# Node sums of a graph layer: other parts, more sums in the written-out end, and centring and scaling on GpSimd

**Trace summary.** How to read it: one execution, slowest core, us unless ns; L and a number is a source line. 1 busy time by engine, 2 the same in 40 slices (tenths; PEclk the granted TensorE clock), 3 DMA queues, 4 the chain that set the end, 5 groups by cost and what they waited for, 6 DMA issues and landing times.

```text
span 2118.6 us, 52813 instructions
## 1 busy us (share of the span) xinstructions
PE 1782.8 (84%) x15778; PEld 1438.0 (68%) x15778; DVE 1452.6 (69%) x3453; ACT 949.2 (45%) x3771; POOL 1560.0 (74%) x1598
## 2 busy tenths in 40 slices
PE   6877777778878887887899999898998999998764
PEld 4655455556666666676788787677886788877764
DVE  6855555566666666666687786677876788777757
ACT  3744444444444444444344444544443444454325
POOL 4777777777777777777777777777777777777744
PEclk9988888889999999998899899999998999999978
DMA  7543433634444444444555555356676455454343
GB/s 195 128 108 98 112 96 96 164 108 126 124 127 117 120 125 121 133 103 128 129 152 154 139 153 132 81 160 154 168 180 146 129 147 148 117 136 122 95 113 81
DMA packets 318276, 273.62 MB, mean 129 GB/s; under 512 B 122460, under 2 KB 267279, under 8 KB 318139
## 3 DMA queue, kind: packets, MB, share of 16 engines
q1 hardware_dynamic: 251555, 210.32, 39.7%
q0 software_dynamic: 50048, 52.95, 7.8%
q10 hardware_dynamic: 16536, 8.68, 1.6%
HBM read 186.66 MB, written 85.11 MB: 128 GB/s over the span
## 4 chain that ended last, share of the span: by engine, by line
POOL 43%; PE 30%; issue 16%; DMA 4%; DVE 2%; SPq 2%; ACT 2%; POOLq 0%; DVEq 0%; ACTq 0%
POOL scattered_rows L609 42%; PE bank L776 9%; PE bank L710 4%; PE bank L727 3%; DMA scattered_rows<-rows,slot 3%; PE bank L720 3%; PE bank L693 2%; PE bank L677 2%; PE bank L701 2%; PE bank L708 1%; PE bank L674 1%; PE bank L691 1%; PE bank L797 1%; PE bank L675 1%; DMA win<-in_x 1%
## 5 line engine op out<-in xcount | busy, mean ns | idle before, releaser
L609 POOL DMA_INDIRECT scattered_rows<-rows,slot x1564 | 1521.8, 973 | 500.0 <-issue 465.6
L1136 DVE TENSOR_REDUCE slot<-bank 128x4 uint32<-128x396 f32 x391 | 221.0, 565 | 431.8 <-DMA scattered_rows<-rows,slot 397.0
L776 PEld LDWEIGHTS bank<-back_all,index_f 128*128 128x128 f32 x3528 | 437.0, 197 | 21.5 <-issue 12.8
L776 PE MATMUL bank<-back_all,index_f 128*128 128x65 f32 x3528 | 431.9, 276 | 10.3 <-DVE acc L1185 10.3
L870 ACT ACTIVATE rows<-rows 128x64 f32<-128x64 f32 x1564 | 411.6, 337 | 0.1
L887 ACT COPY edT<-bank 128x256 f32<-128x256 f32 x391 | 143.9, 368 | 565.2 <-PE bank L701 562.9
L879 ACT COPY xg<-bank 128x256 f32<-128x256 f32 x391 | 145.9, 373 | 490.8 <-PE bank L720 470.5
L674 PE MATMUL bank<-hot,drop_own 128*128 128x396 bf16 x391 | 139.8, 358 | 216.5 <-DVE slot L1136 215.6
L710 PE MATMUL bank<-W2d,h 128*128 128x128 f32 x1564 | 303.5, 321 | 0.0
L727 PE MATMUL bank<-edT,W1d 128*128 128x256 f32 x782 | 281.3, 443 | 3.9 <-ACT edT L887 3.9
L1175 DVE TENSOR_TENSOR index_f<-bank,back_all 128x1024 f32<-128x1024 f32 (+3 forms) x245 | 271.9, 1110 | 0.1
(11 more groups left out here) (124 smaller groups left out, 2610.0 us busy)
## 6 DMA issues: line engine op xcount, KB each, us to landing
ed<-in_edge_attr SPq DMA_DIRECT2D x390, 128.0 KB
rel_all<-relative_dst SPq DMA_DIRECT2D x194, 256.0 KB
back_all<-scattered_rows SPq DMA_DIRECT2D x98, 264.0 KB
scattered_rows<-rows,slot POOLq DMA_INDIRECT x1564
back_all<-scattered_rows SPq DMA_DIRECT2D x49, 330.0 KB
win<-in_x SPq DMA_DIRECT2D x391, 32.0 KB
back_all<-scattered_rows SPq DMA_DIRECT2D x49, 198.0 KB
back_all<-scattered_rows SPq DMA_DIRECT2D x49, 132.0 KB
```

Source lines behind the costliest of these rows:

```text
L609: nc.gpsimd.indirect_dma_start(out=rows_dram[:, :], out_offset=bass.IndirectOffsetOnAxis(ap=slot[:, v, j:j + 1], axis=0), in_=rows[:, v, j ...
L776: m = pe.matmul(psSums[un.half][:, b * ACC:(b + 1) * ACC], pick0[un.c][:, un.pick, b * CAP[un.c] + k, :], back0[un.c][:, un.v, b, k, 0:ACC ...
L1136: nc.vector.tensor_reduce(slot[:, u, :], psRank[:, 0:J * NBK].rearrange("p (j b) -> p j b", j=J), AX.X, ALU.max).then_inc(slot_ready, 1)
```

**Timings so far.**

- device time, median of 3 runs: 2118.19 us (2116.37 to 2119.28)
- the profiled execution, its time: 2120.65 us
- the profiled execution, its span: 2118.6 us
- busy: TensorE: 1782.8 us (84%)
- busy: VectorE: 1452.6 us (69%)
- busy: ScalarE: 949.2 us (45%)
- busy: GpSimd: 1560.0 us (74%)
- scatters on GpSimd (L609): x1564, 1521.8 us busy, 973 ns each
- share of the scatters in the chain of waits: 42%

**Task.**

```python
def reference(x, src, dst, edge_attr_64, W1, b1, W2, b2, linear_coef):
    hidden = tanh(edge_attr_64 @ W1 + b1) @ W2 + b2      # 200000 x 64
    msg = x[dst] * hidden
    attn = exp(msg @ linear_coef)                        # 200000 x 1
    num = segment_sum(msg * attn, src, 12500)
    den = segment_sum(attn, src, 12500)                  # broadcast over features
    y = x + where(den > 0, num / den, num)
    return (y - mean(y)) / sqrt(var(y) + 1e-5)           # over the features
```

**Change tried.** The parts get other lengths and capacities: 100, 104, 80, 56, 35 and 16 steps with 5, 5, 4, 3, 2 and 1 tiles per block, instead of 80, 104, 80, 56, 36 and 35 steps with 4, 5, 4, 3, 2 and 2 tiles. `UNITS` and `LOOPS` are set to it. 42 of the 49 units of the fifth part are summed in the written-out end instead of 14 behind the steps in the form of units; the end now has 24 groups of the fifth part ahead of the 28 of the sixth. Squares are taken by ScalarE from the row that is not centred, with the mean as bias, for all stretches. GpSimd writes the centred rows to another buffer (`z`) and, for the first six stretches, scales them too, one stretch late; VectorE did that scaling before. The stores of finished stretches follow the next stretch's squares on ScalarE.

The diff, cut:

```diff
-STARTS = (0, 80, 184, 264, 320, 356)
+STARTS = (0, 100, 204, 284, 340, 375)
 PARTS = len(STARTS)
-CAP = (4, 5, 4, 3, 2, 2)
-FULL = (304, 432, 304, 208, 112, 112)
-RINGS = (4, 6, 8, 8, 12)
-PICKS = (4, 3, 4, 5, 8)
-UNITS = {11: ((0, 4, 0, 16),), 22: ((0, 5, 0, 16),), 24: ((1, 6, 0, 16),), 32: ((1, 1, 0, 16),),
-         34: ((2, 9, 0, 16),), 39: ((2, 4, 0, 16),), 40: ((2, 4, 0, 10),),
-         41: ((3, 11, 0, 16),), 42: ((3, 11, 0, 16),), 43: ((3, 11, 0, 16),), 44: ((3, 11, 0, 16),),
-         45: ((3, 5, 0, 5), (4, 3, 11, 16)), 46: ((4, 11, 0, 16),), 47: ((4, 11, 0, 16),), 48: ((4, 10, 0, 14),)}
-AT_END = 14
-LOOPS = {2: (8, None, 0, ((1, 12),)), 12: (10, 0, 4, ((2, 9),)), 25: (7, 1, 6, ((3, 12),)), 35: (4, 2, 8, ((4, 20), (5, 20)))}
-LOOP_AT = (4, 6, 9, 0, 0)
+CAP = (5, 5, 4, 3, 2, 1)
+FULL = (400, 432, 304, 208, 112, 32)
+RINGS = (6, 6, 8, 8, 12)
+PICKS = (3, 3, 4, 5, 8)
+UNITS = {13: ((0, 3, 8, 16),), 14: ((0, 6, 0, 16),), 21: ((0, 4, 0, 11),), 26: ((1, 3, 8, 16),), 27: ((1, 6, 0, 16),), 34: ((1, 4, 0, 11),),
+         36: ((2, 4, 8, 16),), 37: ((2, 7, 0, 16),), 41: ((2, 7, 0, 16),), 42: ((2, 7, 0, 16),),
+         43: ((3, 6, 8, 16),), 44: ((3, 11, 0, 16),), 45: ((3, 11, 0, 16),), 46: ((3, 11, 0, 16),), 47: ((3, 10, 0, 14),),
+         48: ((4, 7, 4, 14),)}
+AT_END = 42
+LOOPS = {2: (10, None, 0, ((1, 9),)), 15: (6, 0, 6, ((2, 15),)), 28: (6, 1, 6, ((3, 14),)), 38: (3, 2, 8, ((4, 28), (5, 28)))}
+LOOP_AT = (9, 9, 11, 0, 0)
...
-    TAIL = (PARTS - 1) * NU
+    TAIL = (PARTS - 1) * NU - AT_END
     CLEARS = (7,) + tuple(next(n for n, _, _, cl in LOOPS.values() if c in dict(cl)) + 1 for c in range(1, PARTS))
 
-    SUBS = [(7 * g + a, n) for g in range(NF) for a, n in ((0, 4), (4, 3))]
-    FINISH = [(14 * f, 14, 4 * f + 3) for f in range(6)] + [(84, 7, 25), (91, 4, 26), (95, 3, 27)]
+    SUBS = [(c, b + a, n) for c, first in ((PARTS - 2, NB - 2 * AT_END), (PARTS - 1, 0)) for b in range(first, NB, 7) for a, n in ((0, 4), (4, 3))]
+    LATE = 2 * AT_END // 7 * 2
+    FINISH = [(14 * f, 14, LATE + 4 * f + 3) for f in range(6)] + [(84, 7, LATE + 25), (91, 4, LATE + 26), (95, 3, LATE + 27)]
...
+        z = [t[:, first:first + 14 * D].rearrange("p (b f) -> p b f", b=14) for t, first in ((rows_flat, 0), (rows_flat, 14 * D), (ed_flat, 0))]
...
-            for o in range(NU - AT_END, NU):
-                put(still_unit(PARTS - 2, o))
...
-            for u in range(UNROLL):
-                sp.wait_ge(scattered[u], 16 * J * len(range(u, NG, UNROLL)))
-            C = CAP[-1] * P
-            for k, (b, n) in enumerate(SUBS):
+            for k, (c, b, n) in enumerate(SUBS):
+                C = CAP[c] * P
+                if k == LATE:
+                    for u in range(UNROLL):
+                        sp.wait_ge(scattered[u], 16 * J * len(range(u, NG, UNROLL)))
                 if k >= TR:
                     sp.wait_ge(sum_made, TAIL + k - TR + 1)
-                sp.dma_start(back1[:, k % TR, 0:n, :, :],
-                             rows_dram[PART[-1] + b * C:PART[-1] + (b + n) * C, :].rearrange("(b p k) f -> p b k f", b=n, k=CAP[-1])).then_inc(back1_in[k % TR], 16)
+                sp.dma_start(back1(k), rows_dram[PART[c] + b * C:PART[c] + (b + n) * C, :].rearrange("(b p k) f -> p b k f", b=n, k=CAP[c])).then_inc(back1_in[k % TR], 16)
...
+                def stretch(f):
+                    b, n, _ = FINISH[f]
+                    pool.wait_ge(rstd_ready, f + len(FINISH) * again + 1)
+                    pool.wait_ge(y_centred, f + SHARED * again + 1)
+                    nc.gpsimd.tensor_tensor(result(f)[:, 0:n, :], result(f)[:, 0:n, :], var[:, place(f), 0:n, :].to_broadcast([P, n, D]), ALU.mult).then_inc(z_scaled, 1)
+
                 for f, (b, n, _) in enumerate(FINISH[:SHARED]):
                     q = place(f)
                     m = f + SHARED * again
                     pool.wait_ge(den_ready, f + len(FINISH) * again + 1)
                     if f >= YR or again:
-                        pool.wait_ge(out_done[q], 16 * outs_before(f, again))
+                        pool.wait_ge(y_squared, f - YR + len(FINISH) * again + 1)
                     nc.gpsimd.tensor_tensor(y[q][:, 0:n, :], acc[:, b:b + n, 0:D], den[:, q, 0:n, :].to_broadcast([P, n, D]), ALU.mult).then_inc(y_scaled, 1)
                     pool.wait_ge(y_scaled, m + 1)
                     nc.gpsimd.tensor_tensor(y[q][:, 0:n, :], y[q][:, 0:n, :], xres[:, b:b + n, :], ALU.add).then_inc(y_added, 1)
+                    if f > 0:
+                        stretch(f - 1)
                     pool.wait_ge(mean_ready, f + len(FINISH) * again + 1)
-                    nc.gpsimd.tensor_tensor(y[q][:, 0:n, :], y[q][:, 0:n, :], mean[:, q, 0:n, :].to_broadcast([P, n, D]), ALU.add).then_inc(y_centred, 1)
+                    if f >= ZR or again:
+                        pool.wait_ge(out_done[out_place(f)], 16 * outs_before(f, again))
+                    nc.gpsimd.tensor_tensor(result(f)[:, 0:n, :], y[q][:, 0:n, :], mean[:, q, 0:n, :].to_broadcast([P, n, D]), ALU.add).then_inc(y_centred, 1)
...
-                if f < SHARED:
-                    act.wait_ge(y_centred, f + SHARED * again + 1)
-                    for k in range(n):
-                        m = nc.scalar.activation(sq[:, k, :], y[q][:, k, :], ACT.Square, accum_out=var[:, q, k, :])
-                else:
-                    act.wait_ge(mean_ready, turn)
-                    for k in range(n):
-                        m = nc.scalar.activation(sq[:, k, :], y[q][:, k, :], ACT.Square, bias=mean[:, q, k, :], accum_out=var[:, q, k, :])
+                act.wait_ge(mean_ready, turn)
+                for k in range(n):
+                    m = nc.scalar.activation(sq[:, k, :], y[q][:, k, :], ACT.Square, bias=mean[:, q, k, :], accum_out=var[:, q, k, :])
                 m.then_inc(y_squared, 1)
...
-                        if f > 0 and k == FINISH[f][2] + 5:
-                            send(f - 1, again)
                     finish(f, again)
-                    if f > 0 and (again or FINISH[f][2] + 5 > len(SUBS)):
+                    if f > 0:
                         send(f - 1, again)
...
-                dve.wait_ge(rstd_ready, m + 1)
-                if f < SHARED:
-                    nc.vector.tensor_tensor(y[q][:, 0:n, :], y[q][:, 0:n, :], var[:, q, 0:n, :].to_broadcast([P, n, D]), ALU.mult).then_inc(y_ready, 1)
-                else:
+                if f == SHARED - 1:
+                    dve.wait_ge(rstd_ready, m + 1)
+                    dve.wait_ge(y_centred, f + SHARED * again + 1)
+                    nc.vector.tensor_tensor(result(f)[:, 0:n, :], result(f)[:, 0:n, :], var[:, q, 0:n, :].to_broadcast([P, n, D]), ALU.mult).then_inc(y_ready, 1)
+                if f >= SHARED:
+                    dve.wait_ge(rstd_ready, m + 1)
                     for k in range(n):
                         i = nc.vector.tensor_scalar(y[q][:, k, :], y[q][:, k, :], mean[:, q, k, :], var[:, q, k, :], ALU.add, ALU.mult)
                     i.then_inc(y_ready, 1)
```

More of the change, by code:

```diff
@@ L74, in node_sums_kernel @@
     NU = NB // 2
-    TAIL = (PARTS - 1) * NU
+    TAIL = (PARTS - 1) * NU - AT_END
     CLEARS = (7,) + tuple(next(n for n, _, _, cl in LOOPS.values() if c in dict(cl)) + 1 for c in range(1, PARTS))
-    SUBS = [(7 * g + a, n) for g in range(NF) for a, n in ((0, 4), (4, 3))]
-    FINISH = [(14 * f, 14, 4 * f + 3) for f in range(6)] + [(84, 7, 25), (91, 4, 26), (95, 3, 27)]
+    SUBS = [(c, b + a, n) for c, first in ((PARTS - 2, NB - 2 * AT_END), (PARTS - 1, 0)) for b in range(first, NB, 7) for a, n in ((0, 4), (4, 3))]
+    LATE = 2 * AT_END // 7 * 2
+    FINISH = [(14 * f, 14, LATE + 4 * f + 3) for f in range(6)] + [(84, 7, LATE + 25), (91, 4, LATE + 26), (95, 3, LATE + 27)]
     SHARED = 7
     YR = 4
+    ZR = 3
     ZP = 32
@@ L193, in node_sums_kernel, with back1, pick1 @@
         pick0 = [table_f[:, 0:PICKS[c] * 2 * CAP[c] * P].rearrange("p (u k n) -> p u k n", u=PICKS[c], k=2 * CAP[c]) for c in range(PARTS - 1)]
-        back1 = table_i[:, 0:TR * 4 * CAP[-1] * ROW].rearrange("p (u b k f) -> p u b k f", u=TR, b=4, k=CAP[-1])
-        pick1 = table_f[:, 0:TP * 4 * CAP[-1] * P].rearrange("p (u k n) -> p u k n", u=TP, k=4 * CAP[-1])
+        def back1(k):
+            c, b, n = SUBS[k]
+            first = k % TR * 4 * CAP[-2] * ROW
+            return table_i[:, first:first + n * CAP[c] * ROW].rearrange("p (b k f) -> p b k f", b=n, k=CAP[c])
+        def pick1(k):
+            c, b, n = SUBS[k]
+            first = k % TP * 4 * CAP[-2] * P
+            return table_f[:, first:first + n * CAP[c] * P].rearrange("p (k n) -> p k n", n=P)
         fix = sb("fix", [P, YR + 2, 14, 1])
@@ L200, in node_sums_kernel @@
              for first, n in ((0, 14), (14, 14), (28, 14), (42, 14), (56, 4), (60, 3))]
+        rows_flat = rows[:, :, :, :].rearrange("p u j f -> p (u j f)")
+        ed_flat = ed[:, :, :].rearrange("p u f -> p (u f)")
```

(55 more changed lines are left out.)

**Effect.** New time over old: 1.0058, so slower.

The changed kernel takes 2130.63 us (median of 5 runs, 2129.03 to 2137.46); the kernel before takes 2118.44 us (5 runs, 2116.37 to 2120.73). The ratio is 1.0058, with a 95% interval of 1.0045 to 1.0071: 12.2 us slower, where 8.9 us less was forecast.

A forecast was written before the change was run, and what follows sets the result against it. GpSimd was taken as the limit: its scatters until 2024.85, then its 7.5 us of work per stretch. First scaling +5, six stretches -12, end -1.5 gave -8.5 us, so 2109.5 us, range 2101 to 2117.

The forecast's parts named there:

- the pace that was to pay for this: Finishing stretches behind the last step: 7.5 us apart instead of 9.47, so six stretches save 12 us.
- the first scaling would come 5 us later: Behind the last step: GpSimd's first scaling moves from 2043.5 to about 2048.5, as one-tile groups begin near 2040.
- a stretch would take 7.5 us instead of 9.47: Finishing: GpSimd's 1.69 + 2.09 + 1.69 + 1.69 us and small gaps make 7.5 us; six stretches save 12 us.
- the end behind the seventh stretch would lose 1.5 us: After the seventh stretch: the 18.3 us to the end lose the centring, about 1.5 us.
- the scatters would end as before: Steps: GpSimd's 1564 scatters, 1.27 us apart, still end at 2024.85; the schedule nowhere asks more tiles per eight steps.
- The feared case: Last four rounds: TensorE, with 50 more tiles, falls behind; scatters end 12 us late, giving 2122 us; slower overall had 0.07.
- forecast 5 - 12 - 1.5 = -8.5 us: Whole kernel: first scaling 5 us later, six stretches save 12 us, the end loses 1.5 us; 2109.5 us predicted.

**Why the prediction was wrong.**

The main cause of the measured outcome: in the changed kernel the written-out end behind the last scatter takes 101.9 us instead of 93.8, because it begins later and nothing of the pace that was to pay for this came. TensorE has 43.3 us of the fifth part's sums to make before it can begin with the last part, whose first group so starts 17.9 us behind the last scatter instead of 5.8. With half of those sums left out (they are missing from that kernel's output) the kernel took 2116.34 us instead of 2130.63. The other part of the loss, about 4 us, is scatters that end later.

**That the first scaling would come 5 us later: right, in part by luck.** It comes 24.38 instead of 18.65 us behind the last scatter, 5.7 us later. The estimate took the pitch of 3.49 us for seven blocks from rows of TensorE at full clock, and the changed kernel keeps it: its groups of 16 records begin at 2044.63 and 2048.12. But the fifth part's groups began 25.4 us ahead of the last scatter's end, where the forecast had 26.9 (2024.85 - 1998), and lasted 43.3 us instead of 41.9. The last part's first 14 blocks made up for both: from its first group to the scaling it took 6.5 us (2058.11 - 2051.61) instead of the forecast 8.5. With the new parts and the old finishing the distance was 23.95 us.

**That a stretch would take 7.5 us instead of 9.47: wrong, and this is the step that failed.** The forecast added up GpSimd's four operations, saw that VectorE loses half its picks and a scaling, and made the busiest engine the limit. But a stretch is a ring of waits, and when the operations that the change removes left the one ring, another, hardly shorter one set the pace:

- Before, the ring went mean (VectorE), centring (GpSimd), squares, square root, copy (ScalarE), turning (TensorE), addition, scaling, mean (VectorE), 9.52 us in all. GpSimd's 3.38 us of idle were its wait in this ring, not spare room.
- A second ring ran beside it, through ScalarE and TensorE alone: copy, squares, square root, copy, turning, two groups of sums, copy. In the kernel before ScalarE waited only 0.99 us in it for the centring. It alone sets about 8.5 us for a stretch (an estimate, 9.52 - 0.99). In the changed kernel half the tiles could take 1.5 us from it, with the groups in 1.04 and 0.82 instead of 1.91 and 1.48 us, and longer squares add 1.2 us: about 8.2 us by this estimate, so 7.5 us was out of reach even at the full clock.
- With the new parts alone and the old finishing, the interval was 9.42 us: half the picks and half the tiles together were worth 0.05 us. VectorE's amount of work was not the limit.
- With the new finishing alone and the old parts, it was 10.88 us: the centring and a 1.09 us scaling left the first ring, and a stretch became longer.
- What made it longer is read from the chain of waits. Fourteen squares with the mean as bias take 4.66 us of the chain, without a bias 3.46 us. And ScalarE, free of the centring, now waits for its own copy of the next group, which TensorE delivers late: its groups of 8 and 6 records take 1.92 and 1.49 us there, at a mean granted clock of 0.66, while the same groups took 1.04 and 0.82 us in the dense stretch at 2051 us. The second ring is 10.33 us from start to start in the changed kernel, about 2 us over that estimate. The lower clock accounts for most of it: 1.55 us in the two groups alone. With half of the fifth part's sums left out it was 9.35 us once, when its first group took 0.95 us of the chain, and 10.33 us the next time, when that group took 1.71 us.
- With squares of the centred rows, and the rest of the change kept, the middle intervals fell to between 9.3 and 9.5 us, but the time stayed at 2130.93 us, since the seventh stretch had its squares wait for GpSimd's scaling and centring and gave 3.2 us back.

The Trainium skill's page "ScalarE: Activation LUTs", section "What ACT_TABLE_LOAD costs", says that each pointer operand of an ACTIVATE, such as a bias with one value per partition, adds about 93 ns. An estimate from that page's figure is 1.3 us more for 14 squares. The trace agrees: a square takes 0.33 us with the bias and 0.24 us without, and 14 of them take 4.66 and 3.46 us of the chain, 1.2 us apart.

**That the end behind the seventh stretch would lose 1.5 us: wrong.** It takes 19.3 instead of 18.3 us. The work in it is as long as before: VectorE's last operation ends 12.6 us behind the stretch's scaling, 12.5 before. The centring is off the path, and the squares of the seventh stretch begin 4.9 instead of 5.9 us behind its scaling. But they are longer, and the store of the sixth, which waits for GpSimd's scaling, stands ahead of the eighth's squares on ScalarE, so that these begin 8.2 us behind the seventh's scaling in both kernels. The other 1.0 us lies behind the last store's issue. It is there with the new parts and the old finishing too (19.3 us), and its cause stays open.

**That the scatters would end as before: right in the middle, wrong at the start.** The feared case, TensorE with 50 more tiles in the last four rounds falling behind, did not come: from 110 us to the last scatter no interval is more than 0.15 us over 1.274 us. But in the first 110 us the gaps between scatters add up to 12 to 18 us in four profiles of kernels with the new parts and their clearing, and to 8 to 10 us in two with the old ones. One part of this was tested: clearing 240 instead of 208 rows of each block in the kernel before cost about 4 us (ratio 1.0018, 1.0007 to 1.0028). Undoing just this in the changed kernel brought nothing measurable (2130.57 us). What delays its start in full stays open; the start was not looked at for the forecast, which was its second mistake.

By size: forecast 5 - 12 - 1.5 = -8.5 us; in the profiles 5.7 + 1.4 + 1.0 = +8.1 us, and about 4 us for the scatters. The interval of the stretches alone makes 13.4 us of the 21 us between forecast and result.

**What to carry to other kernels.**

Where several engines hand a tile round in a ring and each is only half busy, don't sum an engine's work: write down the ring with its durations, once with the operations that go and once with those that come, and look for the next ring that closes when the first one shortens. An engine's idle time in such a ring can be its place in it and no room for more work. How long the next ring is can be read beforehand from the slack in it, here the 0.99 us that ScalarE waited for the centring. And work shifted behind a stage is free only up to the idle time there: the fifth part's groups began 25.4 us ahead of the end of the scatters (2033.73 - 2008.33) and lasted 43.3 us (2051.61 - 2008.33), and what stood over pushed the last part out.

**What the runs showed of the hardware.**

Half the matmuls took as long as all of them: with one tile per block a four-block group took 1.92 us behind 3.3 us of idle, and with two tiles 1.91 us behind 1.4 us of idle. The granted clock goes with it: in the 40 us that begin 10 us behind the first scaling it was 0.64 in the changed kernel, 0.73 with the new parts alone, 0.83 with the new finishing alone and 0.96 in the kernel before. The clock's two levels are 2.4 and 1.2 GHz, and the factor of two between them is what the halved work should have gained. With the new parts alone, TensorE had less work in a ring of nearly the same length (9.42 against 9.47 us), and its granted clock was lower.

VectorE was held by GpSimd's new scaling. The small operation that turns a sum into a mean took 0.82 us in the changed kernel, where it took 0.17 us before:

```profile
2092.10 1.03 DVE L1283 TENSOR_REDUCE mean<-back_all 128x14 f32<-128x896 f32 x1
2093.17 0.82 DVE L1285 TENSOR_SCALAR mean<-mean 128x14 f32<-128x14 f32 x1
```

It ends at 2093.99, and GpSimd's scaling, begun at 2092.27, ends at 2093.96. The next small operation on 14 columns, at 2094.88, took 0.90 us and so ends within 0.03 us of GpSimd's centring (2095.75). The reduction ran beside it unhindered. The Trainium skill's "GPSIMD Engine Reference", section "Specifications", says that GpSimd shares its SBUF interfaces with VectorE, with contention for VectorE instructions in a two-port mode or with two SBUF inputs. For two SBUF inputs the trace of the kernel before agrees:

```profile
2098.70 1.68 DVE L1238 TENSOR_TENSOR fix<-acc,fix 128x4 f32<-128x4 f32 x1
```

This operation on four columns, which on seven columns took 0.17 us at 2093.19, ends at 2100.38, and GpSimd's centring, begun at 2098.68, at 2100.37. The held operation of the changed kernel has one input tensor, and the trace does not show in which mode it ran. It was not on the binding chain there, as the squares of its stretch began 1.4 us behind the mean.
